# First mixer of a four-layer network: 64x64 fp32 tiles on TensorE, larger taps on VectorE

### What is the reference?

```python
def _relu_linear_att(qkv):
    B, C, H, W = qkv.shape
    qkv = qkv.reshape(B, -1, 3 * DIM, H * W)
    q = jax.nn.relu(qkv[:, :, :DIM])
    k = jax.nn.relu(qkv[:, :, DIM:2 * DIM])
    v = qkv[:, :, 2 * DIM:]
    v = jnp.concatenate([v, jnp.ones_like(v[:, :, :1])], axis=2)
    vk = jnp.einsum('bhdn,bhen->bhde', v, k)
    out = jnp.einsum('bhde,bhen->bhdn', vk, q)
    out = out[:, :, :-1] / (out[:, :, -1:] + EPS)
    return out.reshape(B, -1, H, W)
qkv = _conv(x, qkv_w, qkv_b)
s3 = _conv(_conv(qkv, dw3_w, dw3_b, groups=C3, pad=1), pw3_w, pw3_b, groups=HEADS)
s5 = _conv(_conv(qkv, dw5_w, dw5_b, groups=C3, pad=2), pw5_w, pw5_b, groups=HEADS)
multi = jnp.concatenate([qkv, s3, s5], axis=1)
att = _relu_linear_att(multi)
return _conv(att, proj_w, proj_b)
```

### What was edited?

Every product of the mixer that had zero quarters, but for the first six (`wq_bd` on `xn`), is cut into 64-row tiles placed side by side in the PE array by `tile_position`. A tap on PE is four fp32 products of 512 columns with a 64x64 diagonal block; the high and low parts, their buffers and GpSimd's subtractions go. The second row half of such a product writes the other column half from a copy with the halves swapped (`qswap`), made by six DMAs. Rows of the 5x5 taps on PE go from (0, 1, 2) to (0, 2, 2) for `t` = 0, 1, 2. DVE's taps are unrolled, cover two images with the padding rows between them (34 lines of 16), and go in another order: all of `t` = 0, then half 0 of `t` = 1 and 2, then half 1. Accumulators grow to match, PSUM banks are given out anew, and PE takes half 0 of the third scale before half 1 is due.

```diff
-PE_ROWS = (0, 1, 2)
-RING = 8
-NDC = P + P // DIM
+PE_ROWS = (0, 2, 2)
...
-                act.activation(diag[:, i % RING, 0, :], ident[:], ACT.Copy, scale=par_hi[:, t, w:w + 1].bitcast(F32))
-                act.activation(diag[:, i % RING, 1, :], ident[:], ACT.Copy, scale=par_lo[:, t, w:w + 1])\
-                    .then_inc(S("diag_ready"), 1)
+                act.activation(diag[:, i % RING, :], ident2[:], ACT.Copy, scale=par[:, t, w:w + 1]).then_inc(S("diag_ready"), 1)
 
         def run_job(pe, job):
 
             steps = taps(job)
+            t = JOBS[job][1]
+            pe.wait_ge(S("qpad_done"), 2 * t + 2)
+            pe.wait_ge(S(f"swapped{t}"), 32)
+            if job == 0:
+                pe.wait_ge(S("qpad_done"), 3 * 2)
+            elif job >= 2:
+                pe.wait_ge(S("dw_read"), job - 1)
             for n, (s, t, dy, dx) in enumerate(steps):
                 i, off = FIRST[job] + n, (dy - DWK[s] // 2, dx - DWK[s] // 2)
                 pe.wait_ge(S("diag_ready"), i + 1)
-                if n == 0:
-                    pe.wait_ge(S("qlo_done"), QLO[t])
-                    if job >= 2:
-                        pe.wait_ge(S("dw_read"), job - 1)
-                for k, (w, pixels) in enumerate(((0, qhi), (0, qlo), (1, qhi))):
-                    for ch in range(NCH):
-                        mm = nc.tensor.matmul(ps[:, job_bank(job) + ch, :], diag[:, i % RING, w, :],
-                                              shifted(pixels[t], ch, *off), start=(n == 0 and k == 0),
-                                              stop=(n == len(steps) - 1 and k == 2))
+                for r in range(2):
+                    rows = slice(64 * r, 64 * r + 64)
+                    for a in range(2):
+                        src = shifted(qpad[t], r, *off) if a == r else shifted(qswap[t], 0, *off)
+                        mm = nc.tensor.matmul(ps[64 * a:64 * a + 64, JOB_BANK[job] + r, :], diag[rows, i % RING, :], src[rows],
+                                              start=(n == 0), stop=(n == len(steps) - 1), tile_position=(64 * r, 64 * a))
                 mm.then_inc(S("diag_used"), 1)
...
+            at = 256 * ch if s < 2 else 0
+            for t in range(QKV if s else 1):
+                for a in range(2):
+                    rows = slice(64 * a, 64 * a + 64)
+                    w = pw2[rows, (s - 1) * QKV + t, 0, :] if s else wq_bd[rows, 0, 64 * a:64 * a + 64]
+                    for jj in range(2):
+                        j = 2 * ch + jj
+                        src = acc_image(s - 1, t, j) if s else xn[:, j * SP:(j + 1) * SP]
+                        mm = nc.tensor.matmul(ps[64 * jj:64 * jj + 64, Q_BANK[s] + a, at:at + 256], w, src[rows],
+                                              start=(t == 0), stop=(s == 0 or t == QKV - 1), tile_position=(64 * a, 64 * jj))
...
         def kv_products(pe, s, ch):
...
+            bank = KV_BANK[s][ch]
+            for k in range(4):
+                tt = 4 * ch + k
+                for t in range(QKV if s else 1):
+                    for a in range(2):
+                        rows = slice(64 * a, 64 * a + 64)
+                        w = pw2[rows, (s - 1) * QKV + t, 1:3, :] if s else wq_bd[rows, 1:3, 64 * a:64 * a + 64]
+                        src = acc_tokens(s - 1, t, tt) if s else xn[:, tt * P:(tt + 1) * P]
+                        nc.tensor.matmul(ps[:, bank + a, k * P:(k + 1) * P], src[rows], w, start=(t == 0), stop=False,
+                                         tile_position=(64 * a, 0))
+                for a in range(2):
+                    rows = slice(64 * a, 64 * a + 64)
+                    mm = nc.tensor.matmul(ps[:, bank + a, k * P:(k + 1) * P], ones[rows, :], kvbias[rows, s, :, :], start=False,
+                                          stop=True, tile_position=(64 * a, 0))
+            mm.then_inc(S("kv_done"), 1)
...
+        def kvm_products(pe, s, ch):
+
...
+            for a in range(2):
                 for i in range(2):
...
+                    for jj in range(2):
+                        tt = 4 * ch + 2 * jj + i
+                        mm = nc.tensor.matmul(ps[64 * jj:64 * jj + 64, KVM_BANK[s][ch], a * KVW:(a + 1) * KVW],
+                                              kvt[:, tt, a, 0:C], kvt[:, tt, a, C:2 * C + 1], start=(i == 0), stop=(i == 1),
+                                              tile_position=(0, 64 * jj))
+            mm.then_inc(S("kvm_done"), 1)
...
+                    k = 2 * a + i
+                    for jj in range(2):
+                        rows = slice(64 * jj, 64 * jj + 64)
+                        at = ch * CH + k * P
+                        mm = nc.tensor.matmul(ps[:, ND_BANK[s][ch] + jj, k * NDC:(k + 1) * NDC], Q[s][rows, at:at + P],
+                                              vkm[rows, ch, a, :], start=True, stop=True, tile_position=(64 * jj, 0))
+            mm.then_inc(S("numden"), 1)
...
+            run_job(pe, 3)
+            pe.wait_ge(S("att_read"), 2)
+            turn_weights(range(4, 7))
+            run_job(pe, 4)
+            for ch in range(NCH):
+                q_products(pe, 1, ch)
+            for ch in range(NCH):
+                kv_products(pe, 1, ch)
+            for ch in range(NCH):
+                kvm_products(pe, 1, ch)
+            for ch in range(NCH):
+                attend_products(pe, 1, ch)
+
+            pe.wait_ge(S("q_read"), 4)
+            pe.wait_ge(S("kvs_done"), 4)
+            q_products(pe, 2, 0)
+            kv_products(pe, 2, 0)
+            pe.wait_ge(S("q_read"), 5)
+            kvm_products(pe, 2, 0)
+            attend_products(pe, 2, 0)
+            pe.wait_ge(S("kvs_done"), 5)
+            q_products(pe, 2, 1)
+            pe.wait_ge(S("att_done"), 4)
+            kv_products(pe, 2, 1)
+            for ch in range(NCH):
+                attend_turn(pe, 1, ch)
+            pe.wait_ge(S("q_read"), 6)
+            kvm_products(pe, 2, 1)
+            pe.wait_ge(S("att_read"), 3)
+            attend_turn(pe, 2, 0)
+            attend_products(pe, 2, 1)
+            project(pe, 0)
+            pe.wait_ge(S("att_read"), 4)
+            attend_turn(pe, 2, 1)
+            project(pe, 1)
...
-            for t in QLO_ORDER:
-                pool.wait_ge(S("qkv_read"), 2 * t + 2)
-                nc.gpsimd.tensor_tensor(qlo[t], qpad[t], qhi[t].bitcast(F32), ALU.subtract).then_inc(S("qlo_done"), 1)
...
+        A_TAPS, BC_TAPS = 2 * 25, 2 * 5 * (5 - PE_ROWS[1])
+        TAPS = (A_TAPS, A_TAPS + BC_TAPS, A_TAPS + 2 * BC_TAPS)
 
         def conv0_vector(dve):
             ln_vector(dve, 0)
             dve.wait_ge(S("par_done"), 1)
-            for t in qhi[1:]:
-                nc.vector.memset(t.bitcast(F32), 0.0).then_inc(S("qhi_zero"), 1)
-
-            nc.vector.tensor_copy(bias_hl[:, :, :, 0], par[:, :, QKVB0:QKVB0 + NSC]).then_inc(S("bias_split"), 1)
-            nc.vector.tensor_copy(par_hi[:], par[:, :, 0:DWN]).then_inc(S("tap_weights"), 1)
-            dve.wait_ge(S("bias_split"), 1)
-            nc.vector.tensor_tensor(bias_hl[:, :, :, 1], par[:, :, QKVB0:QKVB0 + NSC], bias_hl[:, :, :, 0].bitcast(F32), ALU.subtract)\
-                .then_inc(S("bias_split"), 1)
-            dve.wait_ge(S("tap_weights"), 1)
-            nc.vector.tensor_tensor(par_lo, par[:, :, 0:DWN], par_hi[:].bitcast(F32), ALU.subtract).then_inc(S("tap_weights"), 1)
-
-            def tap(t, ch, row, dx, i, first, at):
-
-                w = DW0[1] + dx
-                j = 2 * ch + i
-                if isinstance(row, int):
-                    src = qpad[t][:, PAD0 + j * PIMG + (row - 2) * ROW + dx - 2:][:, 0:IMG * ROW]
-                    wt = par[:, t, w + 5 * row:w + 5 * row + 1]
-                else:
-                    src = qpad[t][:, bass.ds(row * ROW + (PAD0 + j * PIMG - 2 * ROW + dx - 2), IMG * ROW)]
-                    wt = par[:, t, bass.ds(row * 5 + w, 1)]
-                src = src.rearrange("p (r c) -> p r c", c=ROW)[:, :, 0:IMG]
-                o = acc[1][t][:, j * SP:(j + 1) * SP].rearrange("p (r c) -> p r c", c=IMG)
-                if first:
+            count = [0]
+
+            def tap(t, ch, n):
+
+                row, dx = n // 5, n % 5
+                w = spot(1, row, dx)
+                at = PAD0 + 2 * ch * PIMG + (row - 2) * ROW + dx - 2
+                lines = ROW + IMG
+                src = qpad[t][:, at:at + lines * ROW].rearrange("p (r c) -> p r c", c=ROW)[:, :, 0:IMG]
+                o = acc[1][t][:, 2 * ch * AIMG:2 * ch * AIMG + lines * IMG].rearrange("p (r c) -> p r c", c=IMG)
+                wt = par[:, t, w:w + 1]
+                if n == 0:
                     ins = nc.vector.tensor_scalar(o, src, wt, par[:, t, DWB0 + 1:DWB0 + 2], ALU.mult, ALU.add)
                 else:
-                    dve.wait_ge(S("tap"), row * 10 + (at + 2 * dx + i - 1))
+                    if count[0] >= 2:
+                        dve.wait_ge(S("tap"), count[0] - 1)
```

(199 more changed lines are left out.)

231 lines of the change are left out of this document (81 added, 150 removed).

### What does the profiler show before the change?

How to read it: one execution, slowest core, us unless ns; L and a number is a source line. 1 busy time by engine, 2 the same in 40 slices (tenths; PEclk the granted TensorE clock), 3 DMA queues, 4 the chain that set the end, 5 groups by cost and what they waited for, 6 DMA issues and landing times. The chain is left out here.

```text
span 626.3 us, 11716 instructions
## 1 busy us (share of the span) xinstructions
PE 559.1 (89%) x4265; PEld 309.2 (49%) x4265; DVE 406.8 (65%) x755; ACT 276.8 (44%) x563; POOL 199.9 (32%) x234
## 2 busy tenths in 40 slices
PE   6799999899889999966998867779999978999995
PEld 3377777466534444425473213534566635444552
DVE  6999999911137577744955476356477752847775
ACT  3845293222236544434736833156544432464442
POOL 6630000010000199854002200000199930007994
PEclk9799989999979999987968979979999999899999
DMA  3530000000000973204301845000944200069331
GB/s 46 141 81 2 0 1 2 0 1 1 1 1 10 214 170 101 56 1 136 97 1 16 180 95 144 24 1 27 234 120 103 69 0 1 1 145 202 110 102 26
DMA packets 48691, 41.72 MB, mean 67 GB/s; under 512 B 18639, under 2 KB 33999, under 8 KB 48638
## 3 DMA queue, kind: packets, MB, share of 16 engines
q1 hardware_dynamic: 48366, 40.75, 27.4%
q10 hardware_dynamic: 272, 0.26, 0.1%
HBM read 39.00 MB, written 0.98 MB: 64 GB/s over the span
## 5 line engine op out<-in xcount | busy, mean ns | idle before, releaser
L392 PE MATMUL ps<-xn,wu 64*64 64x512 f32 x1664 | 219.3, 612 | 0.9 <-ACT area L473 0.9
L654 DVE TENSOR_TENSOR area<-ps,area 128x512 f32<-128x512 f32 x192 | 123.7, 686 | 76.2 <-PE ps L392 73.0
L541 POOL TENSOR_TENSOR X<-X,area 128x512 f32<-128x512 f32 x69 | 88.0, 1276 | 227.9 <-DVE area L669 222.5
L473 ACT ACTIVATE area<-ps 128x512 f32<-128x512 f32 x192 | 104.2, 595 | 119.7 <-PE ps L392 119.7
L392 PEld LDWEIGHTS ps<-xn,wu 64*64 64x64 f32 x1664 | 91.2, 137 | 94.7 <-issue 47.9
L408 PE MATMUL ps<-area,wd 64*64 64x512 f32 x448 | 116.9, 598 | 10.5 <-DVE area L666 6.1
L417 PE MATMUL ps<-area,wd 64*64 64x512 f32 x448 | 117.0, 599 | 0.2
L1134 DVE SCALAR_TENSOR_TENSOR area<-area 128x256 f32<-128x256 f32 x236 | 104.5, 517 | 0.5
L779 PE MATMUL ps<-R 128*128 128x512 f32 x252 | 67.2, 429 | 1.5 <-ACT area L964 1.5
L408 PEld LDWEIGHTS ps<-area,wd 64*64 64x64 f32 x448 | 30.6, 133 | 60.9 <-issue 22.7
L779 PEld LDWEIGHTS ps<-R 128*128 128x128 f32 x252 | 48.8, 195 | 18.2 <-ACT area L964 1.6
(11 more groups left out here) (269 smaller groups left out, 609.5 us busy)
## 6 DMA issues: line engine op xcount, KB each, us to landing
R<-gates SPq DMA_DIRECT2D x112, 256.0 KB, 5.4
wu<-in_L_ffn_w SPq DMA_DIRECT2D x48, 128.0 KB, 2.9
wd<-in_L_ffn_w SPq DMA_DIRECT2D x12, 128.0 KB, 2.8
area<-area SPq DMA_DIRECT2D x2, 448.0 KB, 3.5
wu<-in_L_ffn_W SPq DMA_DIRECT2D x4, 128.0 KB, 2.9
out<-X SPq DMA_DIRECT2D x4, 128.0 KB, 2.4
gates<-gT SPq DMA_DIRECT2D x6, 64.0 KB, 1.6
X<-in_x SPq DMA_DIRECT2D x1, 256.0 KB, 3.8
```

Source lines behind the costliest of these rows:

```text
L392: mm = nc.tensor.matmul(ps[cols, bank, :], wu[rows, wb, e, k, cols], xn[rows, g * CH:(g + 1) * CH], start=True, stop=True, tile_position=( ...
L473: nc.scalar.activation(act_s[:, half, :], ps[:, h1_bank(l, p, half), :], ACT.Silu)\
L541: nc.gpsimd.tensor_tensor(X[:, g * CH:(g + 1) * CH], X[:, g * CH:(g + 1) * CH], tmp[:, q % TR, :], ALU.add)\
L654: nc.vector.tensor_tensor(hid[:, u % HR, :], ps[:, half, :], act_s[:, half, :], ALU.mult)\
```

### How long did it take before?

| | |
|---|---|
| median of the timed runs | 631.27 us |
| profiled execution | 628.54 us |
| its span | 626.3 us |
| PE busy | 559.1 us (89%) |
| weight loads of PE (PEld) busy | 309.2 us (49%) |
| DVE busy | 406.8 us (65%) |
| ACT busy | 276.8 us (44%) |
| POOL busy | 199.9 us (32%) |

### What happened to the run time?

The kernel now needs 5.6% less time.

The changed kernel takes 595.36 us (median of 4 runs, 593.87 to 596.7) against 630.13 us for the kernel before on the same chip: a ratio of 0.9437, 95% interval 0.9398 to 0.9477, or 35 us less. The forecast was 575 us, range 562 to 592. The span of the profiled run fell from 626.3 to 592.0 us. The last X update of the first mixer now ends at 138.68 + 0.75 = 139.4 us, where it ended at 175.9: 36.5 us less, so the whole gain lies in the mixer; the part behind it took 452.6 us in place of 450.4.

What follows compares the result with a forecast made beforehand. The prediction took DVE's taps to bound the first mixer, with PE off the path: 631.3 us, less 59 for a mixer ending near 117 instead of 175.9, plus 3 for the clock, gives 575 us, range 562 to 592.

Steps and rivals of the forecast that it cites:

- The price of DVE's taps: First mixer, DVE's 5x5 taps: 0.71 us per larger tap of 544 elements, 110 taps, 78 us.
- The end of the taps near 99 us: First mixer, DVE: taps running from 18.5 us, with 3 us of attention, end near 99 us.
- PE's 47 taps for 25 us: First mixer, PE: 47 taps of four 64x64 products cost about 25 us, where 42 taps took 67.2.
- The 0.132 us: PE's forecast price of one 64x64 fp32 product of 512 columns, from 219.3 / 1664.
- fall off the path: First mixer: PE no longer sets the pace, as its taps and key, value and query products shrink; DVE is the bound.
- The 18 us behind the last tap: First mixer's end: the third scale's second half behind DVE's taps takes 18 us, 21.7 before; mixer ends near 117.
- The 3 us for the clock: Added to the forecast time: 3 us given back for a lower granted clock after PE idles in the last taps.

Runs made afterwards that it cites:

- the first pause alone: Changed kernel with one wait added: before its 21st tap DVE waits until GpSimd's two masks of the first scale are done; 585.2 us, ratio 0.9289.

### Why the forecast of 575 us was too low

The main cause of the measured outcome, 595.4 us against 630.1, is that both busy engines have less work in the first mixer, which ends at 139.4 us in place of 175.9: TensorE (PE) is busy there for 109.0 us in place of 159.3, VectorE (DVE) for 93.1 in place of 127.5. DVE's taps over two images cost 0.70 us each for 110 in place of about 0.40 for 240; with that part alone undone (taps of one image, 220 of them) the kernel took 608.4 us, so it carries 13 us. The other 22 us come with the rest of the change, on PE and around it (64-row tiles, no high and low parts, a new order); PE's taps took 43.1 us for 47 where 42 had taken 67.2. How the 22 us divide among these parts was not measured.

The forecast was 20 us too low. Two of its steps failed, when DVE's taps end and what PE's taps cost, and a third fell with them, the stretch behind the last tap.

- **The price of DVE's taps** held: 0.71 us forecast, 41.16 / 59 = 0.70 measured.
- **The end of the taps near 99 us** failed. The forecast let DVE run on with nothing to wait for and saw in GpSimd only a burden that goes. But the masks between the key-value products and the attention products are GpSimd's, they read SBUF, and taps without a gap between them did not let them in: the first mask took 23.25 us, where one took 0.73 in the midst of the old taps, and ended right behind the last of 48 taps in an unbroken row. PE stood 13.6 us for it, its second job of taps came late, DVE stood 2.9 us for the attention and 8.7 us for that job, and the taps ended at 108.2 us. The second scale's mask waited 3 us for the last tap in its turn. With two pauses of 1.1 us in DVE's taps, and nothing else changed, the taps ended at 98.1 us and the kernel took 581.8 us: what the pauses took away of the lock-out is worth 13.5 us. With each tap made to wait for the one before it, which made the taps themselves longer (0.83 us each), it took 583.5. The Trainium skill, page "SBUF — State Buffer", section "Who interferes with whom", says: "A DVE instruction with two SBUF inputs contends with a GpSimd instruction that reads SBUF". By the section "Summary: rules for kernel authors" of the same page, the second one to issue is blocked until the first finishes. The traces agree with the conflict, but show a longer block where DVE's instructions follow one another closely: 23.25 us, the time of 33 taps of 0.70 us. Here the measurement decides.
- **PE's 47 taps for 25 us** were mis-sized. The 0.132 us, taken for one fp32 product of 512 columns, was the time per instruction in the trace, and such a product leaves two; the 47 taps took 43.1 us, 0.23 us a product. The sign was in the old trace, where three fp32 query products stood as six instructions. So PE did not fall off the path, and the second scale and half of the third were not over before DVE's last tap, as the forecast had assumed.
- **The 18 us behind the last tap** were 31.2 as measured and still 26.9 with the two pauses. What set them was the chain of work from the second scale's mask on, most of it on PE (busy 26.8 of the 31.2 us): from the end of that mask to the last X update it took 30.9 us in the changed kernel, 31.2 with the first pause alone and 31.9 with both. Where DVE's taps, slowed by making each wait for the one before it, ended at 111.4 us, the stretch behind them was 17.2 us, with all 47 taps on PE. With the two pauses, 18 of PE's 47 taps left out (six of nine of each 3x3 sum) and the second pause where the mask then fell due, they were 17.8 us and the kernel took 572.3 us. With the same taps left out but the pause at its old place, 6 taps before DVE's end, it took 581.0: the mask took 14 us, which swallowed all that PE had gained.
- **The 3 us for the clock** can't be taken apart from the rest. The effect is there: after 13.6 us of idleness PE's 32 attention instructions ran at a granted clock of 0.50, the lower of its two levels (1.2 of 2.4 GHz), and took 3.7 us; with a pause that let the mask in they came right behind PE's taps, at 1.00, and took 2.0 us.

Together the two steps cover the miss: the pauses took 13.5 us off 595.4, and 18 taps fewer, which bring PE's taps near the forecast's 25 us (27.9 measured), with the second pause moved to fit, another 9.5. That leaves 572.3 us, against 575 forecast with its 3 us for the clock, and 572 without. That the two agree so closely is in part luck: in this last kernel the third scale's mask still took 6.4 us, to the end of the taps, and how much of the 9.5 us came from moving the pause is not known.

### What carries over to other kernels?

When DVE's instructions with two SBUF inputs are packed more tightly, look at every GpSimd instruction that falls among them and at who waits for it: here a wait of 1.1 us at the right place was worth 10 us, and even a gap after every tap, at 0.13 us each, paid for itself. A pause helps only if it lies where GpSimd's work falls due; when something upstream gets faster it has to move with it. And before an instruction's pitch is taken as a price, count how many instructions one product of the program leaves in the trace.

### What did the runs show of the hardware?

- A GpSimd mask, which reads SBUF, stood behind a whole row of two-input DVE instructions: 23.2 us behind 544-element taps (pitch 0.70 us, duration 0.78, so each overlapped the next), 28.6 us behind 256-element ones. With each tap waiting for the last one's end it was done in 0.8 us. It is not so every time: in the kernel before with its tap loop unrolled, masks that followed directly on other GpSimd work took 0.5 us each among the taps, and why is open.
- It works the other way too, one instruction at a time: in the kernel before with its tap loop unrolled, two DVE operations with one input, on 256 elements, took 6.34 us together, where two such took 0.73 at the start of the taps, and the tap behind them 3.37 us, while GpSimd ran its subtractions of 3.2 us each.
- The hardware loop cost DVE little: its taps came every 0.405 us, the unrolled ones every 55.51 / 140 = 0.397 us, and the unrolled kernel was no faster (633.8 against 630.5 us). With the loop GpSimd's first subtraction took 3.3 us, unrolled 17.2; it fits this that the loop's register operations kept the way open.
- An fp32 product of TensorE left two instructions in the trace (376 for 188 products), and a tap of four 64x64 products of 512 columns cost 0.86 us at the full granted clock.
